# GpSimd takes over VectorE's share of the softmax sums, the normalisation and the weight split

**Trace summary.** How to read it: one execution, slowest core, us unless ns; L and a number is a source line. 1 busy time by engine, 2 the same in 40 slices (tenths; PEclk the granted TensorE clock), 3 DMA queues, 4 the chain that set the end, 5 groups by cost and what they waited for, 6 DMA issues and landing times.

```text
span 1606.6 us, 22991 instructions
## 1 busy us (share of the span) xinstructions
PE 1448.5 (90%) x7748; PEld 796.0 (50%) x7748; DVE 902.1 (56%) x1091; ACT 636.3 (40%) x768; POOL 816.6 (51%) x402
## 2 busy tenths in 40 slices
PE   7989898989898988989898989898989797999998
PEld 3344444444444444444454444444444363778777
DVE  5545565556655656565656565665666636544442
ACT  4234343444443434444344434343434333232232
POOL 1025666556655666566657665765577667201000
PEclk9999999999999999999999999999999899999999
DMA  5230001000100010001000100010004021111000
GB/s 148 66 114 1 14 15 41 14 14 15 41 14 14 15 43 15 14 15 44 12 14 15 50 8 20 19 38 8 21 15 148 7 67 68 30 55 52 13 13 13
DMA packets 55012, 53.95 MB, mean 34 GB/s; under 512 B 13745, under 2 KB 41332, under 8 KB 54900
## 3 DMA queue, kind: packets, MB, share of 16 engines
q1 hardware_dynamic: 54900, 52.50, 10.6%
HBM read 34.79 MB, written 17.56 MB: 33 GB/s over the span
## 4 chain that ended last, share of the span: by engine, by line
PE 68%; DVE 19%; issue 8%; ACT 3%; DMA 1%; POOL 1%; DVEq 0%; SPq 0%; ACTq 0%; POOLq 0%
PE ps_o L1394 20%; DVE mxh L995 13%; PE ps_x L1267 11%; PE ps_s L1381 10%; PE ps_x L1480 6%; PE ps_o L1320 4%; PE ps_s L1480 4%; DVE acc_d L1022 3%; PE ps_s L1442 3%; PE ps_o L1308 2%; PE ps_o L1335 2%; PE ps_o L1309 1%; ACT prob L833 1%; DVE acc_d L1031 1%; PE ps_s L1250 1%
## 5 line engine op out<-in xcount | busy, mean ns | idle before, releaser
L658 POOL TENSOR_TENSOR acc<-acc,prob 128x1024 f32<-128x1024 f32 x256 | 621.9, 2429 | 373.6 <-ACT prob L833 357.9
L995 DVE TENSOR_REDUCE mxh<-ps_x 128x2 f32<-128x804 f32 x512 | 509.6, 995 | 421.9 <-PE ps_x L1267 421.4
L833 ACT ACTIVATE prob<-ps_s,keybias 128x1024 f32<-128x1024 f32 x416 | 451.4, 1113 | 569.5 <-PE ps_s L1381 559.4
L1394 PE MATMUL ps_o<-prob,vp 128*64 128x512 f32 x1664 | 416.1, 622 | 1.6 <-DMA vp<-v_scratch 1.6
L1267 PE MATMUL ps_x<-kh,qh 64*128 64x402 f32 x1024 | 227.2, 440 | 123.1 <-DVE mxh L995 118.0
L1267 PEld LDWEIGHTS ps_x<-kh,qh 64*128 64x128 f32 x1024 | 98.5, 189 | 403.1 <-DVE mxh L995 277.3
L1394 PEld LDWEIGHTS ps_o<-prob,vp 128*64 128x64 f32 x1664 | 102.8, 138 | 189.8 <-issue 172.7
L1381 PE MATMUL ps_s<-qh,kh 64*128 64x512 f32 x832 | 168.1, 400 | 0.0
L1381 PE MATMUL ps_s<-shift,one_sel 64*128 64x512 f32 x832 | 167.7, 398 | 0.0
L1381 PE MATMUL ps_s<-ql,kh 64*128 64x512 f32 x832 | 167.6, 398 | 0.0
L1381 PE MATMUL ps_s<-qh,kl 64*128 64x512 f32 x832 | 167.3, 397 | 0.0
(11 more groups left out here) (154 smaller groups left out, 1275.0 us busy)
## 6 DMA issues: line engine op xcount, KB each, us to landing
rb<-r_scratch SPq DMA_DIRECT2D x64, 128.0 KB, 3.0
o_scratch<-o_sb SPq DMA_DIRECT2D x32, 256.0 KB, 2.1
otb<-o_scratch SPq DMA_DIRECT2D x4, 2048.0 KB, 8.0
v_scratch<-vsb SPq DMA_DIRECT2D x13, 512.0 KB, 3.2
vp<-v_scratch SPq DMA_DIRECT2D x8, 832.0 KB, 5.1
xs<-in_x SPq DMA_DIRECT2D x4, 512.0 KB, 6.9
xres<-in_x SPq DMA_DIRECT2D x1, 2048.0 KB, 12.9
out<-obuf SPq DMA_DIRECT2D x8, 256.0 KB, 2.1
```

Source lines behind the costliest of these rows:

```text
L658: gp.tensor_tensor(a, so_far, prob[slot(u, s)][:, :, :], ALU.add).then_inc(sums_p, 1)
L833: act.activation(prob[slot(u, s)][:, :, :], ps_s[s % S_BUFS][:, :, :], ACT.Exp, bias=keybias[:, kt:kt + 1], scale=SCALE).then_inc(p_made, 1)
L995: dve.reduce_max(mxh[:, :, qt, quarter], ps_x[:, :, 0:MXW], AX.X).then_inc(x_free, 1)
L1394: last = pe.matmul(ps_o[qb % 2][rows(g), :], vp[u][:, kt, rows(g)], prob[slot(u, s)][:, g, :], start=(kt == 0), stop=(kt == KT - 1))
```

**Timings so far.**

| quantity | before |
| --- | --- |
| median of 3 runs (lowest, highest) | 1603.79 us (1596.63, 1611.69) |
| the profiled execution: own time, span | 1608.35 us, 1606.6 us |
| TensorE matmuls busy | 1448.5 us (90% of the span) |
| VectorE busy | 902.1 us (56%) |
| ScalarE busy | 636.3 us (40%) |
| GpSimd busy | 816.6 us (51%) |
| mean granted TensorE clock | 0.965 of full speed |

**Task.**

```python
q = layer_norm(layernorm(x), g_norm) @ Wq                 # 2048 x 1024
k, v = split(context @ Wkv)                               # 1601 x 1024 each
k, v = concat(null_kv[0], k), concat(null_kv[1], v)       # 1602 keys per head
sim = (q * 64**-0.25) @ (k * 64**-0.25).T, masked
attn = softmax(sim)                                       # per head, over 1602 keys
x = x + layer_norm(concat_heads(attn @ v) @ Wout, g_out)
h = [y, -y] with y = layernorm(x)
h = relu(s0 * (h @ (+1/-1 of k0))) * 2                    # 512 -> 1024
h = relu(s1 * (h @ (+1/-1 of k1))) * 2                    # 1024 -> 1024
x = x + s2 * (h @ (+1/-1 of k2))                          # 1024 -> 256
```

**Change tried.** GpSimd now adds all tiles 1 to 12 of a block, in order, with one semaphore `sums_made` in place of two. It also multiplies each block's output by the reciprocals, but for the last block of the kernel, where VectorE does it as before, and it splits off the rest of the query weights. It does these in its own order: the product of a block stands behind the last addition of the next block, and that of the third block behind the first addition of the next pair. VectorE keeps the maxima, the reciprocals and the rests of K and Q. The eight ring tiles become one tensor, and the partial sum `acc_d` goes. The weights for the next pair are rounded in cycle 4 and not 6, and the tail's first output block moves up by a cycle.

```diff
@@ -46,7 +46,7 @@
 CYCLES = STEPS // 2
 RING = 8
 S_BUFS = 2
-YC, SUMS_P, SUMS_D = 4, 10, 2
+YC, SUMS = 4, KT - 1
 
 assert STEPS % 2 == 0 and (STEPS - RING // 2) % RING == 0
 assert 4 * MXW >= KEYS and 4 * MXW <= KPAD and KPAD % 4 == 0
@@ -57,10 +57,10 @@
 V_BESIDE_K = [0, 2, 2, 3]
 
 
-K_AT, Q_AT, MX_AT, L_AT, C_AT = (3, 5, 6, 8), (11, 12, 16, 19), (23, 4, 10, 17), (9, 15, 22, 2), (18, 19)
-SPLIT_WQ_AT = 6
+K_AT, Q_AT, MX_AT, L_AT, C_AT = (3, 5, 6, 8), (11, 12, 16, 19), (23, 4, 10, 17), (9, 15, 22, 2), (17, 18)
+SPLIT_WQ_AT = 4
 SA_THREE = {2, 3, 5, 6, 8, 9, 11, 12, 15, 16, 19, 22}
-RECIP_AT, NORM_AT = (11, 17, 24, 4), (13, 19, 0, 6)
+RECIP_AT = (11, 17, 24, 4)
 HEAD_SA = 6
 
 
@@ -153,15 +153,9 @@
     return sum(job[0] != "C" for _, job in jobs)
 
 
-D_TILES = (4, 5, 6)
-
-
 def freed_by(s):
 
-    qb, kt = s // KT, s % KT
-    if kt in D_TILES:
-        return "D", SUMS_D * qb + (1 if kt < 6 else 2)
-    return "P", SUMS_P * qb + {0: 1, 1: 1, 2: 2, 3: 3, 7: 4, 8: 5, 9: 7, 10: 8, 11: 9, 12: 10}[kt]
+    return SUMS * (s // KT) + max(s % KT, 1)
 
 
 def plan_chain():
...
@@ -651,45 +643,57 @@
                 b = blocks(n, qb)
                 a = acc[qb % 2][:, :, :]
                 s = KT * qb + kt
-                done = freed_by(s)[1] - SUMS_P * qb
                 gp.wait_ge(p_made, S_BUFS + STEPS * n + s + 1)
-                gp.wait_ge(sums_p, 1 + SUMS_P * b + done - 1)
-                so_far = prob[slot(u, s - 1)][:, :, :] if kt == 1 else a
-                gp.tensor_tensor(a, so_far, prob[slot(u, s)][:, :, :], ALU.add).then_inc(sums_p, 1)
-
-            def add_other(n, qb):
+                gp.wait_ge(sums_made, 1 + SUMS * b + kt - 1)
+                so_far = prob[:, slot(u, s - 1), :, :] if kt == 1 else a
+                gp.tensor_tensor(a, so_far, prob[:, slot(u, s), :, :], ALU.add).then_inc(sums_made, 1)
+
+            def normalise_o(n, qb):
 
                 b = blocks(n, qb)
-                a = acc[qb % 2][:, :, :]
-                gp.wait_ge(sums_d, SUMS_D * (b + 1))
-                gp.wait_ge(sums_p, 1 + SUMS_P * b + 5)
-                gp.tensor_tensor(a, a, acc_d[:, :, :], ALU.add).then_inc(sums_p, 1)
+                gp.wait_ge(r_loaded, 32 * (b + 1))
+                gp.wait_ge(o_copied, b + 1)
+                gp.tensor_tensor(o_sb[qb % 2][:, :], o_sb[qb % 2][:, :], rb[:, :], ALU.mult).then_inc(norm_done, 1)
+
+            def split_weights(nn):
+
+                gp.wait_ge(wq_rounded, nn + 1)
+                gp.tensor_tensor(wq_lo[:, :, :], wqp[:, :, :], wq_hi[:, :, :].bitcast(F32), ALU.subtract).then_inc(wq_split, 1)
 
             def body(pair, plan, first, last):
                 n, half, u = pair
 
                 for qb in range(QB):
-                    for kt in range(1, KT):
-                        if kt not in D_TILES:
-                            add(n, u, qb, kt)
-                        if kt == 8:
-                            add_other(n, qb)
-                        if last and (qb, kt) in ((3, 2), (3, 8)):
-
-                            r = (kt - 2) // 6
+                    for i in range(1, KT):
+                        add(n, u, qb, i)
+                        if qb == 0 and i == 1 and not first:
+                            normalise_o(n - 1, 2)
+                        if last and qb == 3 and i in (1, 5):
+
+                            r = (i - 1) // 4
                             gp.wait_ge(half_made, 1)
                             gp.wait_ge(y0_var, 2 + r)
                             gp.tensor_scalar(y0var[r][:, :], y0mv[r][:, :, 1], EPS, None, ALU.add).then_inc(y0_root, 1)
                             gp.wait_ge(y0_root, 2 * r + 1)
                             gp.tensor_tensor(y0rs[r][:, :], y0var[r][:, :], minus_half[:, :], ALU.pow).then_inc(y0_root, 1)
+                    if qb == 0 and not last:
+                        split_weights(n + 1)
+                    if qb == 0 and not first:
+                        normalise_o(n - 1, 3)
+                    if qb:
+                        if qb < 3:
+                            normalise_o(n, qb - 1)
                 if last:
+                    normalise_o(n, 2)
 
                     gp.wait_ge(ld_raw, 48)
                     gp.wait_ge(pv_done, RING + STEPS * PAIRS)
                     for k in range(FK):
                         gp.tensor_scalar(w1[:, k, :], k1raw[:, k, :], 2.0, -1.0, ALU.mult, ALU.add).then_inc(w1_made, 1)
 
-            gp.sem_inc(sums_p, 1)
+            gp.sem_inc(sums_made, 1)
+            gp.wait_ge(init, 10)
+            split_weights(0)
             pair_loop(gp, body)
 
 
@@ -825,12 +829,8 @@
                             old = s - RING if s >= RING else s - RING + STEPS
                             m = n if s >= RING else n - 1
                             act.wait_ge(pv_done, STEPS * n + s + 1)
-                            by, count = freed_by(old)
-                            if by == "P":
-                                act.wait_ge(sums_p, 1 + SUMS_P * QB * m + count)
-                            else:
-                                act.wait_ge(sums_d, SUMS_D * QB * m + count)
-                        act.activation(prob[slot(u, s)][:, :, :], ps_s[s % S_BUFS][:, :, :], ACT.Exp,
+                            act.wait_ge(sums_made, 1 + SUMS * QB * m + freed_by(old))
+                        act.activation(prob[:, slot(u, s), :, :], ps_s[s % S_BUFS][:, :, :], ACT.Exp,
                                        bias=keybias[:, kt:kt + 1], scale=SCALE).then_inc(p_made, 1)
                     if c == SPLIT_WQ_AT and not last:
                         round_weights(*after(pair))
...
@@ -979,11 +979,6 @@
                 dve.wait_ge(q_lo, QB * nxt + c + 1)
                 dve.sem_inc(y_job_free, 1)
 
-            def split_weights(nn):
-
-                dve.wait_ge(wq_rounded, nn + 1)
-                dve.tensor_tensor(wq_lo[:, :, :], wqp[:, :, :], wq_hi[:, :, :].bitcast(F32), ALU.subtract).then_inc(wq_split, 1)
-
             def maxima(j, job, pair):
 
                 dn, qb, i = job
@@ -1005,30 +1000,12 @@
                     dve.wait_ge(r_stored, 16 * b)
                 dve.reciprocal(r8[:, :], s8[:, :]).then_inc(rec_made, 1)
 
-            def normalise_o(n, qb):
-
-                b = blocks(n, qb)
-                dve.wait_ge(r_loaded, 32 * (b + 1))
-                dve.wait_ge(o_copied, b + 1)
-                dve.tensor_tensor(o_sb[qb % 2][:, :], o_sb[qb % 2][:, :], rb[:, :], ALU.mult).then_inc(norm_done, 1)
-
-            def add_first(n, u, qb, first):
-
-                b = blocks(n, qb)
-                s = KT * qb + D_TILES[0]
-                dve.wait_ge(p_made, S_BUFS + STEPS * n + s + 2)
-                if not (first and qb == 0):
-                    dve.wait_ge(sums_p, 1 + SUMS_P * (b - 1) + 6)
-                dve.tensor_tensor(acc_d[:, :, :], prob[slot(u, s)][:, :, :], prob[slot(u, s + 1)][:, :, :],
-                                  ALU.add).then_inc(sums_d, 1)
-
-            def add_second(n, u, qb):
-
-                b = blocks(n, qb)
-                s = KT * qb + D_TILES[2]
-                dve.wait_ge(p_made, S_BUFS + STEPS * n + s + 1)
-                dve.wait_ge(sums_d, SUMS_D * b + 1)
-                dve.tensor_tensor(acc_d[:, :, :], acc_d[:, :, :], prob[slot(u, s)][:, :, :], ALU.add).then_inc(sums_d, 1)
+            def normalise_last():
+
+                dve.wait_ge(r_loaded, 32 * QB * PAIRS)
+                dve.wait_ge(o_copied, QB * PAIRS)
+                dve.wait_ge(norm_done, QB * PAIRS - 1)
+                dve.tensor_tensor(o_sb[1][:, :], o_sb[1][:, :], rb[:, :], ALU.mult).then_inc(norm_done, 1)
 
             def statistics_of_block_0(i, j):
 
...
@@ -1105,20 +1080,12 @@
                             rest_of_queries(job[2], j, pair)
                         elif job[0] == "C":
                             statistics_of_block_0(job[2], j)
-                    if c == SPLIT_WQ_AT and not last:
-                        split_weights(n + 1)
                     for qb in range(QB):
-                        if NORM_AT[qb] == c and not (first and qb >= 2):
-                            normalise_o(n - 1 if qb >= 2 else n, qb)
                         if RECIP_AT[qb] == c and not (first and qb == 3):
                             invert(n - 1 if qb == 3 else n, qb, first and qb == 0)
-                        if c == (KT * qb + D_TILES[1]) // 2 + 1:
-                            add_first(n, u, qb, first)
-                        if c == (KT * qb + D_TILES[2]) // 2 + 1:
-                            add_second(n, u, qb)
-                    if last and c == 22:
+                    if last and c == 21:
                         attn_block_0()
-                    if last and c == 25:
+                    if last and c == 24:
                         dve.wait_ge(y0_root, 4)
                         for t in range(4):
                             dve.tensor_scalar(y0[:, t, :], xres[:, t, :], y0mv[1][:, t, 0:1], y0rs[1][:, t:t + 1],
@@ -1181,9 +1148,8 @@
```

(19 more changed lines are left out.)

**Effect.** The kernel now needs 6.7% less time.

The kernel takes 1498.29 us (median of 4 runs, 1498.07 to 1499.41) where the kernel before took 1606.3 us in the runs beside it. The ratio is 0.9332, with a 95% interval of 0.9291 to 0.9373: 6.7% faster.

The account below looks back on a forecast made before the run. TensorE was taken to bound the attention stage, waiting mostly for VectorE's maxima. Of 118 us, less 21 short and 10 longest, 87 were exposed; less 12 for new waits and delays, a 75 us gain gave 1530 us, range 1500 to 1568.

Parts of the forecast that it names:

- Who bounds the stage: Attention stage: TensorE bounds it, busy 90% of the span, and stands still mostly for VectorE's maxima, 118.0 us in 190 waits.
- The sum of the waits: TensorE's waits for VectorE's maxima: 64 long, 126 short at 0.17 us; 118 - 21 - 10 = 87 us exposed, 75 us gained.
- 87 us of waits: Attention stage: waits exposed to VectorE's additions and the normalisation, 118 us less 21 short and 10 for the longest.
- 12 us of new waits and delays: Taken off the 87 us for new waits and delays of the tail, which gives 75 us.
- The longest wait: Last pair: the wait of 10.0 us, taken for the weight build there, stays.
- TensorE's own time was held constant: TensorE's matmuls: the sum takes off only 75 us of waits and has no term for a change in matmul time.
- GpSimd has room: Per block: GpSimd's work about 31 us in 36.5 us, 85% busy; the ring of eight tiles keeps its additions off the path.
- The other side: GpSimd's additions stretch from 2.43 to 3.37 us, 42.3 us a block, kernel about 1715 us; chance of over 1% slower 0.05.
- The normalisation and the split: Attention stage: the 87 us counted as exposed to additions and normalisation together; a share of the split goes into GpSimd's 31 us.

**Why the prediction was wrong.**

The direction and the waits were right, and the size was not: 1530 us with a range of 1500 to 1568 was forecast, and the kernel takes 1498.29 us. The main cause of the gain is that VectorE no longer has its two additions per block, which met GpSimd's additions, became long and held up the maxima that TensorE waits for. It paid twice: TensorE stands still 69.8 us less, and its own matmul time fell by 39.2 us, because its clock falls less often. The forecast counted only the first.

**Who bounds the stage.** The forecast said that TensorE bounds it and stands still mostly for VectorE's maxima, held by VectorE's two additions per block. That holds. With the additions alone moved to GpSimd the kernel took 1494.98 us (0.9317 of before). With two elementwise instructions of the same size per block, whose result nothing reads (unread additions from here on), put on VectorE at the old places, the changed kernel took 1604.08 us, which is the old time (0.9981, interval to 1.0006).

**The sum of the waits.** The forecast took 87 us of waits as exposed, 12 us of new waits and delays, and 75 us of gain. Measured: the waits for the maxima fell by 118.0 - 43.6 = 74.4 us. Waits elsewhere grew by 4.6 us net, mostly in the tail (one behind VectorE of 6.8 us where there had been 0.7, another of 6.2 where there had been 9.4), so that TensorE stood still 69.8 us less. This term was right within about 5 us, in part by luck: the 87 us were 13 too many and the 12 us were 7 too many. Its count was off too: not 64 but 29 waits were longer than 1 us, 86.8 us together, and only 15 longer than 2 us. With the unread additions never two in a cycle, the kernel took 1552.0 us, and a single one left a wait of 1.2 to 1.5 us or none over 1 us. The longest wait, 10.0 us in the last pair, was taken as one that stays. It fell to 5.6 us, and it was back at 10.0 us with the unread additions at the old places.

**The step that failed: TensorE's own time was held constant.** The sum of the forecast has no term for it and gives no reason for that, and it fell by 39.2 us, from 1448.5 to 1409.3 us, for the same 7748 matmuls. In the kernel before the clock was granted at 1.00 ahead of a wait of 4.58 us and at 0.51, the 1.2 GHz level, behind it, and the score matmuls there started every 0.43 us and not every 0.23. By the mean granted clock, (1 - 0.965) x 1606.6 = 56.2 us were lost before and (1 - 0.990) x 1497.6 = 15.0 us after, a difference of 41.2 us beside the measured 39.2. The unread additions at the old places brought both back: waits for the maxima 111.2 us, clock 0.962, busy 1445.4 us. The trace of before had shown the loss, in the clock of 0.965 and in a value matmul's mean of 622 ns beside a median of 592. The Trainium skill describes the same in "TensorE: Matmul & The Clock Gate", section "HAM oscillation — how this bites in real kernels", for a kernel that waits for a DMA in each step: the waits bring the clock down again and again, and a stretch at the lower clock costs its length times one minus 1.2/2.4. By that rule, with the length of such stretches taken from the mean clocks above, the change should save an estimated 41 us of matmul time, and the trace agrees with its 39.2.

**GpSimd has room.** The forecast had GpSimd at about 31 us of work in a block of 36.5 us, and so off the path that sets the end. That holds. Measured: 12 additions of 2.38 us and a product of 1.28 us, with a share of the split about 30 us, in a block of 35.6 us. ScalarE waited for GpSimd's sums for 6.4 us in all, where it had been 9.9 us.

**The other side: GpSimd's additions would stretch.** The forecast feared, with a small chance, that they would grow to 3.37 us, as VectorE's had. They became shorter, 2381 ns in the mean where it was 2429. The forecast also took VectorE's mean of 2.00 us for an addition that is not stretched; such a one takes 1.22 us. The stretching comes from two-input additions of both engines at once, and the change took one of the two parties away. In the kernel before, VectorE's additions took those 1.22 to 1.23 us when GpSimd made none, and 2.77 to 2.78 us almost wholly within GpSimd's. In the changed kernel with the unread two-input instructions on VectorE, three of GpSimd's took 8.93 us while two of VectorE's took 6.07 us; VectorE's were 1.19 us at least and 3.36 us at most. With unread instructions of one input and the same size at the same places, which GpSimd did not stretch (1.222 us at most), the kernel took 1510.72 us and not 1604.08. The Trainium skill has this in "SBUF — State Buffer", section "SBUF: two separate sides": the pair of ports that VectorE and GpSimd share is an exclusive lock, taken for a whole instruction by a VectorE instruction with two inputs in SBUF when GpSimd reads SBUF too, and the loser waits. The trace agrees: 3.36 us at most is no more than one addition of GpSimd (2.37) and one of VectorE (1.19).

**The normalisation and the split.** The forecast put them together with the additions as exposed. They were not: with these two alone moved to GpSimd the kernel took 1608.72 us (1.0009, interval 0.9979 to 1.0039).

What stays open is how far short waits cost clock. The changed kernel with 48 unread delays of 3.7 us on VectorE had 45 waits of 2.2 to 2.5 us and was busy 58.7 us longer (clock 0.947). With waits of 1.2 to 1.5 us it was busy 10.9 us longer, of which the clock of 0.987 accounts for about 5 us; what lies between was not run. Whether the normalisation and the split cost a few us on GpSimd is open too, as the times with and without them, 1498.29 and 1494.98 us, have overlapping intervals.

**What to carry to other kernels.**

When TensorE bounds a stage and waits now and then for some microseconds, count the waits and, beside them, the matmuls behind them that run at the lower clock: here, with 69.8 us of idle time, another 39.2 us of matmul time went. Do not share two-input elementwise work in SBUF between VectorE and GpSimd at the same time, if VectorE also serves TensorE: two additions that take 1.2 us each alone became 6 us together. If such work must stay on VectorE, put it one piece at a time where TensorE has other work: the same 64 unread additions cost 105.8 us where two often fell in one cycle and 53.7 us one to a cycle.

**What the runs showed of the hardware.**

- Waits as short as 2.2 to 2.5 us, repeated some six times per pair of heads, were followed by stretches at the 1.2 GHz level (granted clock 0.68 in the 4 us from the end of one of them). I had expected that of waits from 3.7 us on. In the kernel before, two waits of 1.38 us were followed by such a stretch (granted clock 0.50 for 6.8 us), and most others of that length were not.
- A maximum with one input over 1024 elements per partition in SBUF took 1.167 to 1.222 us in 64 instructions, most of them beside GpSimd's additions, while an elementwise maximum with two inputs of the same size took 1.193 to 3.364 us, and never under 2.1 us where 95% or more of it lay within GpSimd's additions.
- With GpSimd's load up from 816.6 to 994.7 us of busy time, VectorE's maxima, which read PSUM, kept their length: 995 ns before and 997 ns after.
